# Queries and own keys of an attention stage turned by transposing DMAs instead of TensorE

### What is the reference?

```python
def _L0_xattn_ref(x, context, w_qkv, w_proj, b_proj):
    H, D = 16, 8                                  # heads, width of a head
    qkv = (x @ w_qkv.T).reshape(B, N, 3, H, D).transpose(2, 0, 3, 1, 4)
    q, k, v = (qkv[0], qkv[1], qkv[2])
    kv = context.reshape(B, N_c, 2, H, D).transpose(2, 0, 3, 1, 4)
    extra_k, extra_v = (kv[0], kv[1])
    k = jnp.concatenate([extra_k, k], axis=2)     # 64 context keys, 64 own keys
    v = jnp.concatenate([extra_v, v], axis=2)
    attn = softmax(jnp.einsum('bhnd,bhmd->bhnm', q * D ** -0.5, k))
    out = jnp.einsum('bhnm,bhmd->bhnd', attn, v)
    return out.transpose(0, 2, 1, 3).reshape(B, N, C) @ w_proj.T + b_proj
...
x = x + tanh(g_xattn[0]) * _L0_xattn_ref(_layernorm(x), ctx, ...)
x = x + tanh(g_ffn[0]) * _L0_ffn_ref(_layernorm(x), ...)      # mixture of experts, top 1 of 8
x = x + tanh(g_xattn[1]) * _L1_xattn_ref(_layernorm(x), ctx, mask, ...)
x = x + tanh(g_ffn[1]) * _L1_ffn_ref(_layernorm(x), ...)      # top 2 of 8
```

### What was edited?

From the fifth tile on, queries and own keys are no longer turned by TensorE. SP issues three transposing transfers a tile from `stack`, one for the queries straight into `qc` and one for each sequence's own keys straight into `ktp`, as soon as both parts stand in `stack`. With them go eight of the twelve transposes, the copy of ScalarE and the copy of VectorE for these tiles. TensorE waits for the transfers' semaphore before the tile's first scores, and ScalarE before it writes `stack` again. The negated maxima are placed by one transfer a tile instead of four. The last chunks of the three inputs share one semaphore.

```diff
@@ -304,14 +304,29 @@
         def by_seq(bank):
             return bank.rearrange("p (g b t) -> p b g t", g=G, b=2)
 
+        def turned_on_pe(tile):
+            return tile.turn is None and tile.n < 4
+
+        def stack_seen(eng, tile):
+
+            eng.wait_ge(stack_turned[tile.par], 48 * (tile.pair - 1))
+
+        def stack_freed(eng, tile, name):
+
+            if tile.turn is None and tile.n < 6:
+                eng.wait_ge(S[name], tile.freed())
+            else:
+                eng.wait_ge(stack_turned[tile.par], 48 * (tile.pair - 2))
+
         def bank16(b):
             return PS[:, b, :].bitcast(F16)
 
 
         TILE_CHUNKS = [(0, 2), (2, 8), (8, NT)]
-        x_in = [sem(f"x_in{c}") for c in range(3)]
-        ck_in = [sem(f"ck_in{c}") for c in range(3)]
-        cv_in = [sem(f"cv_in{c}") for c in range(3)]
+        rest_in = sem("rest_in")
+        x_in = [sem(f"x_in{c}") for c in range(2)] + [rest_in]
+        ck_in = [sem(f"ck_in{c}") for c in range(2)] + [rest_in]
+        cv_in = [sem(f"cv_in{c}") for c in range(2)] + [rest_in]
         consts_in = sem("consts_in")
         weights_in = sem("weights_in")
         qkv_in, qkv_ready = sem("qkv_in"), sem("qkv_ready")
@@ -327,6 +342,7 @@
                  "o_kept o_turned recip_ready o_normed on_turned on_kept projected x_updated")
         S = {n: sem("a_" + n) for n in names.split()}
         shift_placed = [sem("a_shift_placed0"), sem("a_shift_placed1")]
+        stack_turned = [sem("a_stack_turned0"), sem("a_stack_turned1")]
 
         for n in "stats moments var_eps copied normed kept xnT_done xnT_kept routed".split():
             S["r_" + n] = sem("r_" + n)
@@ -379,7 +395,7 @@
             if tile is not None and tile.turn is None:
                 for c, (lo, _) in enumerate(TILE_CHUNKS):
                     if tile.n == lo:
-                        eng.wait_ge(sems[c], 16)
+                        eng.wait_ge(sems[c], 16 if c < 2 else 48)
                         eng.nop(nofuse=True)
 
         def zero_tails(eng, half):
@@ -418,14 +434,27 @@
             for dst, src in ((shgu, sh_gate_up),):
                 sp.dma_start(dst[:], src).then_inc(more_in, 16)
 
+            def wide(par, w, b):
+                return stack[SEQ * b:SEQ * b + SEQ, par, w, 0:H, :].rearrange("p h c -> p (h c)")
+
+            def turn_stack(s):
+                sp.wait_ge(S["hi_ready"], s.done())
+                sp.wait_ge(S["lo_ready"], s.done())
+                sp.wait_ge(S["scored_t"], s.freed(4, 3, back=16))
+                sp.nop(nofuse=True)
+                sp.dma_start_transpose(qc[:, s.slot], stack[:, s.par, 0, 0:H, :].rearrange("p h c -> p (h c)"))\
+                    .then_inc(stack_turned[s.par], 16)
+                for b in range(2):
+                    sp.dma_start_transpose(own_half(s.slot)[:, b], wide(s.par, 1, b)).then_inc(stack_turned[s.par], 16)
+
             def step(stage):
-                a = stage(3)
+                s, a = stage(1), stage(3)
+                if s and not turned_on_pe(s):
+                    turn_stack(s)
                 if a:
 
                     sp.wait_ge(S["max_kept"], a.done())
-                    for hg in range(HG):
-                        sp.dma_start(qc[32 * hg + 24:32 * hg + 25, a.slot, :, :],
-                                     mT[HG * hg:HG * hg + G, a.par, :]).then_inc(shift_placed[a.par], 16)
+                    sp.dma_start(qc[24:P:32, a.slot, :, :], mT[:, a.par, :]).then_inc(shift_placed[a.par], 16)
 
             walk(sp, NT, LAGS, step)
             zero_tails(sp, 0)
@@ -694,7 +723,7 @@
                     nc.scalar.copy(onT[:, n.par, :], PS[:, 6, 0:P]).then_inc(S["on_kept"], 1)
                 if w:
                     if not (w.turn is None and w.n < 2):
-                        act.wait_ge(shift_placed[w.par], 64 * w.pair)
+                        act.wait_ge(shift_placed[w.par], 16 * w.pair)
                     act.wait_ge(S["max_turned"], w.done())
                     if n:
                         act.wait_ge(S["on_turned"], n.done())
@@ -706,7 +735,7 @@
                     act.wait_ge(S["qkv_done"], f.freed())
                     act.wait_ge(S["xnT_done"], f.done())
                     nc.scalar.copy(xnT[:, f.par, :], PS[:, 4, 0:P]).then_inc(S["xnT_kept"], 1)
-                if s:
+                if s and turned_on_pe(s):
                     act.wait_ge(S["qk_turned"], s.done())
                     nc.scalar.copy(qc[:, s.slot], bank16(5)[:, 0:512].rearrange("p (g t) -> p g t", g=G))\
                         .then_inc(S["q_kept"], 1)
@@ -718,7 +747,7 @@
                     last = nc.scalar.copy(ctx_half(s.slot), by_seq(bank16(6)[:, 0:512]))
                     last.then_inc(S["ctx_kept"], 1)
                 if f:
-                    act.wait_ge(S["qk_turned"], f.freed())
+                    stack_freed(act, f, "qk_turned")
                     act.wait_ge(S["qkv_done"], f.done())
 
                     hi = parts(f.par, 0, 0, 8, 16).rearrange("p w h (c d) -> p w h c d", c=2)
@@ -777,7 +806,7 @@
                     shared_gate(3, 0)
                     shared_gate(3, 1)
 
-            walk(act, NT, 12, step, lambda: act.wait_ge(ck_in[2], 16), drain=gates_in_drain)
+            walk(act, NT, 12, step, lambda: act.wait_ge(rest_in, 48), drain=gates_in_drain)
             act.wait_ge(S["h_acted"], Tile(EARLY - 1).done(2, 1))
 
             def sorted_step(stage):
@@ -1047,7 +1076,7 @@
                 elif k == 12:
                     shared_product(1, 1)
 
-            walk(dve, NT, 13, step, lambda: dve.wait_ge(x_in[2], 16), drain=products_in_drain)
+            walk(dve, NT, 13, step, lambda: dve.wait_ge(rest_in, 48), drain=products_in_drain)
 
             chained = [0]
 
@@ -1310,8 +1339,11 @@
             def scores_for_max(a, half):
 
                 if half == 0:
-                    pe.wait_ge(S["q_kept"], a.done())
-                    pe.wait_ge(S["k_kept"], a.done())
+                    if turned_on_pe(a):
+                        pe.wait_ge(S["q_kept"], a.done())
+                        pe.wait_ge(S["k_kept"], a.done())
+                    else:
+                        stack_seen(pe, a)
                     pe.wait_ge(S["ctx_kept"], a.done())
                 pe.wait_ge(S["maxed"], a.freed(4, 2 * half + 1, back=2))
                 for g in range(G):
@@ -1327,7 +1359,7 @@
             def scores_by_key(b, half):
 
                 if half == 0:
-                    pe.wait_ge(shift_placed[b.par], 64 * (b.pair + 1))
+                    pe.wait_ge(shift_placed[b.par], 16 * (b.pair + 1))
                 pe.wait_ge(S["exped"], b.freed(4, 2 * half + 1, back=2))
                 for seq in range(2):
                     for g in range(G):
```

### What did one profiled run look like?

One profiled execution on the slowest core, in us unless ns is written; L12 is line 12 of the kernel. 1 busy time (PEld: TensorE's weight loads), 2 busy tenths in 40 slices (PEclk: granted clock), 3 DMA queues, 4 the chain that ended last, 5 costly groups with the idle time before them and its releaser, 6 DMA issues. The chain is left out here.

```text
span 494.0 us, 20976 instructions
## 1 busy us (share of the span) xinstructions
PE 445.1 (90%) x6894; PEld 351.6 (71%) x6895; DVE 374.5 (76%) x1201; ACT 288.6 (58%) x803; POOL 319.1 (65%) x779
## 2 busy tenths in 40 slices
PE   1689999999999999987997999987997799999998
PEld 0457777776767777764566888873655799998997
DVE  3578999989898888954569766654766688888984
ACT  1449999999999898874224544434233344444431
POOL 5544775567777777766633556668835898898630
PEclk9999999999999999999799999999999599999999
DMA  7930000000000000000154677751000011111001
GB/s 224 415 143 4 26 26 5 5 10 15 11 12 11 11 11 12 15 15 19 38 165 128 200 224 224 227 161 32 23 11 13 16 40 37 42 37 33 23 23 33
DMA packets 22538, 33.61 MB, mean 68 GB/s; under 512 B 5592, under 2 KB 16656, under 8 KB 21968
## 3 DMA queue, kind: packets, MB, share of 16 engines
q0 software_dynamic: 7552, 20.20, 12.8%
q1 hardware_dynamic: 14352, 12.39, 7.7%
q10 hardware_dynamic: 576, 0.26, 0.2%
HBM read 24.82 MB, written 7.86 MB: 66 GB/s over the span
## 5 line engine op out<-in xcount | busy, mean ns | idle before, releaser
L943 DVE TENSOR_REDUCE negm<-PS 128x4 f16<-128x512 f32 x128 | 81.9, 682 | 0.9 <-PE PS L1321 0.4
L685 ACT ACTIVATE pexp<-PS 128x512 f32<-128x512 f32 x128 | 69.4, 594 | 3.8 <-PE PS L1337 3.2
L1653 PE MATMUL PS<-w,vp 128*128 128x128 f32 x512 | 63.3, 277 | 0.0
L1653 PEld LDWEIGHTS PS<-w,vp 128*128 128x128 f32 x512 | 60.6, 194 | 0.0
L1350 PE MATMUL PS<-pexp,vp 128*32 128x64 f32 x2048 | 49.5, 226 | 0.2
L1547 PE MATMUL PS<-xsT,wst 128*128 128x128 f32 x320 | 44.4, 282 | 3.9 <-DVE stack L1181 1.8
L1547 PEld LDWEIGHTS PS<-xsT,wst 128*128 128x128 f32 x320 | 38.8, 191 | 8.3 <-issue 6.8
L1350 PEld LDWEIGHTS PS<-pexp,vp 128*32 128x32 f32 x2048 | 33.8, 111 | 13.8 <-issue 7.6
L551 POOL DMA_INDIRECT sorted_x<-VALL,posu x32 | 32.8, 1026 | 14.9 <-issue 8.0
L580 POOL DMA_DIRECT2D wst<-in_rt_gate_up_dram x40 | 21.6, 540 | 29.7 <-PE PS L1547 21.0
L1274 DVE TENSOR_TENSOR vp<-PS,xnT 128x1024 f32<-128x1024 f32 x32 | 38.6, 1207 | 0.8 <-PE PS L1630 0.8
(11 more groups left out here) (242 smaller groups left out, 1264.1 us busy)
## 6 DMA issues: line engine op xcount, KB each, us to landing
wst<-in_rt_gate_up_dram POOLq DMA_DIRECT2D x40, 256.0 KB, 3.6
xs<-sorted_x SPq DMA_DIRECT2D x40, 64.0 KB, 3.1
sorted_y<-YS POOLq DMA_DIRECT2D x40, 64.0 KB, 3.2
qc<-mT SPq DMA_DIRECT2D x128, 1.0 KB
out_dram<-X SPq DMA_DIRECT2D x32, 64.0 KB
X<-in_x_dram SPq DMA_DIRECT2D x1, 1536.0 KB, 8.7
CK<-in_ctx_k_dram SPq DMA_DIRECT2D x1, 1536.0 KB, 11.9
CV<-in_ctx_v_swapped_dram SPq DMA_DIRECT2D x1, 1536.0 KB, 16.8
```

The source lines that it names most:

```text
L685: nc.scalar.activation(pexp[:, j, :], PS[:, 2 + j % 2, :], ACT.Exp).then_inc(S["exped"], 1)
L943: dve.tensor_reduce(negm[:, a.par, :, j], PS[:, j % 2, :].rearrange("p (g k) -> p g k", g=G), AX.X, ALU.max, negate=True).then_inc(S["maxe ...
L1653: nc.tensor.matmul(PS[:, 6 + y.par, 0:D], z[:, y.par, e, :], w1[:, e * D:e * D + D], start=(e == 0), stop=False)
```

### How long did it take before?

| | |
|---|---|
| median of 3 runs | 500.4 us (499.69 to 503.02) |
| profiled execution, its own time | 495.59 us |
| its span | 494.0 us |
| granted TensorE clock, mean | 0.983 of full speed |
| TensorE, VectorE, ScalarE, GpSimd busy | 90%, 76%, 58%, 65% of the span |
| copy of turned queries (ScalarE, `qc`), one | 591 ns, from 14.8 to 206.8 us |
| copy of turned own keys (VectorE, `ktp`), one | 0.41 us |
| last scores with keys on the partitions | 222.6 us |
| issue of one placing transfer on SP (128 of them) | 573 ns |

### What was predicted before the run?

The prediction took TensorE's own instruction stream to bound each attention step; 28 tiles times 0.5 us saved gave 14 us, all on the path, with the second half unchanged: 487 us, range 479 to 514.

### Did it help?

Run time went up by 2.3%.

The changed kernel took 513.31 us (median of 10 runs, 507.58 to 517.26) and the kernel before, on the same chip, 500.01 us (10 runs, 495.45 to 503.93). The ratio is 1.0232, 95% interval 1.0179 to 1.0284. Ratios here leave out runs more than 1.5% above a kernel's fastest; here those runs also had a lower clock on average, so medians of all runs stand beside them.

A forecast was written before the change was run, and what follows sets the result against it.

The forecast's parts named there:

- TensorE's own stream sets the step, so removing 0.45 us of transposes and a 0.1 us wait gives 0.5 us a step, 14 us in all: Attention stage: TensorE hardly waits in a 6.2 us step, so the step shrinks to 5.7 us over 28 tiles.
- The three transfers take 4.5 to 6.5 us: One queue, three transposing transfers a tile: 3.1 us from issue to landing, plus 0.6 us or more for each further one.
- Lateness is shared by two steps: Attention stage: 5.4 us are available for the transfers; a latency of 6.4 us costs (6.4 - 5.4) / 2 = 0.5 us a step.
- ScalarE and VectorE do not become the limit, the stages behind keep their length, the placement is neutral: ScalarE falls to about 4.9, VectorE 5.1 us a tile; second half keeps its length; one placement shortens only SP's queue.
- The way to the other side: Attention stage: transposes needing 8.4 us would lengthen each step by 1.0 us, ending about 528 us; chance of over 1% slower 0.24.

### Why was the prediction wrong?

**The main cause.** The change takes eight of twelve transposes a tile from TensorE, and with them the full clock of its attention stage. The kernel before has a granted clock of 1.00 from 50 to 200 us, the changed one 0.91, about 27 us at 1.2 instead of 2.4 GHz. Late landing is not needed for that. With neither TensorE nor the DMAs turning anything, the clock was 0.94 and the kernel took 504.4 us, not less than before; with the eight transposes put back, unread, and nothing else, the clock was 1.00 and it took 499.0 us (medians of ten runs). On one and the same chip, another kernel without any turning took 504.0 us against these 499.0. In the changed kernel itself, putting them back unread brought 513.3 to 504.2 us. The prediction put the clock at nothing and gave no reason: it never asked what less work would do to it.

**The second cause, of like weight.** The transposing transfers land late in some steps. With the unread transposes in both, the kernel with the transfers took 504.2 us and the one without 499.0. Each against the kernel before on its own chip: no turning 4.6 us more, no turning but the unread transposes 0.6 us, the transfers and the unread transposes 4.4 us, the changed kernel 13.3 us. So, by medians of four to ten runs, the clock alone makes about 4 us and the landings alone about 4 us, but both together 12.7 us: the two causes feed each other. The time at half clock from 50 to 200 us was 27 us with the waits and 17 us without, in one trace each, and the mean clock of whole runs was 0.943 and 0.958 in the median. In the trace of the changed kernel the steps with half clock are 10.2 us longer than before and those that end in a wait 4.7 us. What each pause of TensorE adds was not separated further: without the transposes it waits up to 0.5 us in most steps for the maxima copied out by ScalarE, and in the traces with a full clock it does not.

**"TensorE's own stream sets the step, so removing 0.45 us of transposes and a 0.1 us wait gives 0.5 us a step, 14 us in all": this step failed too, and it could have been read before.** The prediction took the work of a busy engine for the length of its step. But the eight transposes stood in a round trip: TensorE turns the maxima, ScalarE copies them to mT, and TensorE's next work waits for mT. In the trace before, mT was done at 155.51 us and TensorE went on at 155.71. TensorE went on 0.05 us after mT where it waited for it, so only about 0.15 us of the 0.45 was to be had, an estimate of 28 x 0.15 = 4 us. Without the transposes the trace shows exactly that wait (TensorE for mT, 5.4 us in 20 times from 50 to 200 us), and the steps at full clock from 72 to 204 us fell only from 6.27 to 6.10 us on average. TensorE's 48.89 busy us of 50 said that it had no gaps, not that each piece of its work held the step: the transposes were the filling of a gap. A suspicion that GpSimd's order held the steps was tried and fell: with GpSimd's reciprocal deviation (rstd) moved ahead of its copies they still took 6.04 us.

**"The three transfers take 4.5 to 6.5 us":** near. From complete halves to first scores it took less than 6.0 us in a quiet step and up to 7.2 us in the worst one looked at. SP alone needs 3.8 us to issue them (1.19 + 2.55, with small gaps), more than the 0.6 us for each further one that the prediction started from. **"Lateness is shared by two steps"** agrees with the trace: a landing 1.63 us late made TensorE wait 1.63 us in one step and not at all in the next, and the six steps that end in such a wait are never neighbours. What was missed is that the latency varies from step to step. Why SP's issue of the two key transfers takes 2.53 us in most steps and up to 3.8 us in some, nearly all before 135 us, stays open.

**ScalarE and VectorE do not become the limit, the stages behind keep their length, the placement is neutral:** right, though by the prediction's own rows ScalarE comes to 5.0 us a tile (45.28/50 of 6.2 us, less 0.59), not 4.9. 272.6 us follow the last scores instead of 271.4, and with the placement alone changed the kernel took 499.4 us against 499.8.

**The way to the other side** was put down to latency alone, 8.4 us of it and 528 us. The kernel did end on the other side, at shorter latencies, and not by them alone.

The Trainium skill, page "TensorE: Matmul & The Clock Gate", section "HAM oscillation — how this bites in real kernels", tells of the clock falling back to half when TensorE waits for DMAs. The traces agree in part: with the transfers and the unread transposes, the one half-clock stretch from 50 to 200 us began 2 us after a 1.76 us wait for a transfer. But the kernels without any such transfer lost the clock too. The same page, "Part 4: PE-mode transpose", says that transposes do not count as activity for the clock in the same way; here the measurement decides: eight fp16 transposes a tile, with the pause that they fill, were all that differed between a granted clock of 0.94 and of 1.00.

### What carries over to other kernels?

Before work is taken off a busy engine, look at what its next instruction waits for at that moment: if another engine's result comes only just before, the work was filling a wait and is worth only the difference. On TensorE, ask also whether the stage keeps its clock, and test it by putting the removed work back unread; here half of the move (only the queries turned by a DMA, 497.2 us, ratio 0.9948, interval 0.9901 to 0.9995) gained a little where the whole of it lost 2.3%.

### What did the runs show of the hardware that was not expected?

- TensorE's granted clock fell in this stage without any long pause. With no transfers to wait for and the longest recorded wait at 0.5 us, 17 of 150 us ran at half clock; with eight more 128x128 fp16 transposes in each step of 6 us, which also fill the wait, none did.
- A half-clock stretch cost about half its length here: 5.4 us of it lay in the step from 153.10 us, which lasted 8.89 us instead of 6.3, so 2.6 us more.
- A transposing transfer took SP 1.20 us to issue for 128x512 fp16 and 1.25 us for 64x512 (medians of 28 and 56), so issue did not shrink with half the rows; a plain one of 4 KB took 0.53 us. The Trainium skill, page "Advanced Engine Details and Errata", section "X-Bar Transpose (TRN2)", calls transpose DMAs as fast as regular ones. In this trace a plain 256 KB load landed 3.6 us after its issue, and the three transposing ones, 256 KB in all, needed 3.8 us of SP for their issue alone.
